# K's exponentials and their signals by half, one PSUM bank each, in the sequence stage

### Which function is being tuned?

```python
# x: (32, 512, 256); one sequence stage, then a block of attention and MLP over selected tokens
k = jnp.einsum('btc,oc->bto', xk, Wk)        # xk, xv, xr: x mixed with x shifted by one token
v = jnp.einsum('btc,oc->bto', xv, Wv)
r = jnp.einsum('btc,oc->bto', xr, Wr)
sr = jax.nn.sigmoid(r)
def step(carry, kv):                          # over the 512 tokens, per channel
    a, b = carry
    kt, vt = kv
    eku = jnp.exp(u + kt)
    out = (a + eku * vt) / (b + eku)
    ek = jnp.exp(kt)
    return ((a * ew + ek * vt, b * ew + ek), out)
...
x = _layernorm(x + einsum('btc,oc->bto', sr * wkv_out, Wo))
x = _layernorm(x + ffn(x))                    # 63 tokens of each sequence by router weight
```

### What does the change do?

The projection of K signals after each half (two matmuls into one bank) in place of once; ScalarE takes both exponentials of the first half, then both of the second; VectorE's scan of a half waits for that half alone. V and R keep one signal each.

```diff
                         for c in range(CC):
                             rhs = xm[s.par][:, m, :] if c == 0 else xc[s.k][:, c, :]
                             last = mm(bank[:, o, :], wa[:, m, c, o * P:(o + 1) * P], rhs, start=(c == 0), stop=(c == CC - 1))
-                    last.then_inc(ready, 1)
+                        if m == 0 or o == CC - 1:
+                            last.then_inc(ready, 1)
...
             def exp_k_of(s):
-                act.wait_ge(k_ready, s.n + 1)
                 if s.had(1):
                     act.wait_ge(ekv_done, s.n)
-                a.activation(ek[:, :, :], psK[:, :, :], ACT.Exp).then_inc(ek_done, 1)
-
-                a.activation(psK[:, :, :], psK[:, :, :], ACT.Exp).then_inc(ekp_done, 1)
+                for c in range(CC):
+                    act.wait_ge(k_ready, CC * s.n + c + 1)
+                    a.activation(ek[:, c, :], psK[:, c, :], ACT.Exp).then_inc(ek_done, 1)
+
+                    a.activation(psK[:, c, :], psK[:, c, :], ACT.Exp).then_inc(ekp_done, 1)
...
             def den_scan_of(s):
 
-                dve.wait_ge(ekp_done, s.n + 1)
                 if s.had(3):
 
                     dve.wait_ge(aggr_done, s.n - 2)
                 for c in range(CC):
+                    dve.wait_ge(ekp_done, CC * s.n + c + 1)
                     last = v.tensor_tensor_scan(bb[:, c, 1:T], ewb[:, c, 0:T - 1], psK[:, c, 0:T - 1], 0.0, ALU.mult, ALU.add)
                 last.then_inc(scan_b_done, 1)
...
                 dve.wait_ge(v_ready, s.n + 1)
-                dve.wait_ge(ek_done, s.n + 1)
+                dve.wait_ge(ek_done, CC * (s.n + 1))
                 v.tensor_tensor(psV[:, :, :], ek[:, :, :], psV[:, :, :], ALU.mult).then_inc(ekv_done, 1)
```

### What did one profiled run look like?

How to read it: one execution, slowest core, us unless ns; L and a number is a source line. 1 busy time by engine, 2 the same in 40 slices (tenths; PEclk the granted TensorE clock), 3 DMA queues, 4 the chain that set the end, 5 groups by cost and what they waited for, 6 DMA issues and landing times. The chain is left out here.

```text
span 879.4 us, 12742 instructions
## 1 busy us (share of the span) xinstructions
PE 786.2 (89%) x4264; PEld 532.1 (61%) x4264; DVE 695.7 (79%) x1328; ACT 496.0 (56%) x906; POOL 511.0 (58%) x463
## 2 busy tenths in 40 slices
PE   7999999999999999987759996577999998799983
PEld 5456565656565655543436564356787776799982
DVE  5878989999989899999998885587567665257773
ACT  2566878787878786755525754553346776422110
POOL 1668787878787878655655777543356553201223
PEclk8999999999999999989979998786789999999996
DMA  7030323231314231222203112221011110000001
GB/s 209 2 119 25 118 62 113 66 119 60 119 60 118 60 119 61 63 77 70 81 22 108 42 32 83 91 91 31 13 32 50 37 60 3 1 1 13 25 25 37
DMA packets 37333, 55.34 MB, mean 63 GB/s; under 512 B 3361, under 2 KB 26529, under 8 KB 37281
## 3 DMA queue, kind: packets, MB, share of 16 engines
q1 hardware_dynamic: 34464, 46.28, 17.0%
q0 software_dynamic: 2816, 8.39, 3.1%
HBM read 35.78 MB, written 18.87 MB: 62 GB/s over the span
## 5 line engine op out<-in xcount | busy, mean ns | idle before, releaser
L749 PE MATMUL ps<-arena,wa 128*128 128x512 f32 x768 | 347.3, 609 | 19.1 <-DVE arena L1410 9.6
L749 PEld LDWEIGHTS ps<-arena,wa 128*128 128x128 f32 x768 | 149.1, 196 | 198.6 <-issue 184.0
L564 POOL TENSOR_TENSOR arena<-arena 128x1024 f32<-128x1024 f32 x32 | 76.3, 2384 | 101.5 <-issue 72.9
L763 PE MATMUL ps<-wa,arena 128*128 128x256 f32 x512 | 133.6, 384 | 0.0
L548 POOL TENSOR_TENSOR arena<-arena 128x512 f32<-128x512 f32 x93 | 119.7, 1316 | 6.1 <-ACT arena L1105 6.1
L555 POOL TENSOR_TENSOR arena<-arena 128x1024 f32<-128x1024 f32 x32 | 75.7, 2364 | 29.4 <-ACT arena L1092 29.4
L763 PEld LDWEIGHTS ps<-wa,arena 128*128 128x128 f32 x512 | 88.6, 193 | 6.8
L1396 DVE TENSOR_TENSOR_SCAN arena<-ewb,ps 128x511 f32<-128x511 f32 x64 | 74.5, 1205 | 15.8 <-ACT ps L1078 14.0
L1447 DVE CUSTOM_DVE_ANT_0 arena<-arena,rwb 128x256 f32<-128x256 f32 x128 | 80.5, 682 | 0.0
L1423 DVE TENSOR_TENSOR_SCAN arena<-ewb,ps 128x511 f32<-128x511 f32 x64 | 74.1, 1199 | 0.0
L1125 ACT ACTIVATE arena<-arena 128x256 f32<-128x256 f32 x128 | 66.0, 589 | 0.0
(11 more groups left out here) (214 smaller groups left out, 1509.4 us busy)
## 6 DMA issues: line engine op xcount, KB each, us to landing
arena<-x_chan SPq DMA_DIRECT2D x32, 512.0 KB, 4.2
out<-arena SPq DMA_DIRECT2D x32, 512.0 KB, 3.2
arena<-x_chan SPq DMA_DIRECT2D x64, 127.8 KB, 3.2
wa<-w_attn SPq DMA_DIRECT2D x1, 1024.0 KB, 7.4
wa<-w_up SPq DMA_DIRECT2D x1, 1024.0 KB, 6.3
wa<-w_down SPq DMA_DIRECT2D x1, 1024.0 KB, 5.4
wqk<-w_qk SPq DMA_DIRECT2D x1, 512.0 KB, 4.7
wv<-w_v SPq DMA_DIRECT2D x1, 256.0 KB, 5.0
```

Source lines behind the costliest of these rows:

```text
L564: g.tensor_tensor(gg[s.par][:, :, :], num[s.par][:, :, :], ld[s.par][:, :, :], ALU.mult).then_inc(g_ready, 1)
L749: last = mm(bank[:, o, :], wa[:, m, c, o * P:(o + 1) * P], rhs, start=(c == 0), stop=(c == CC - 1))
L763: last = mm(psY[:, j, :], gg[s.par][:, c, tokens], wa[:, 3, c, :], start=False, stop=(c == CC - 1))
```

### How fast was the old version?

| | |
|---|---|
| median of 3 runs | 875.18 us (874.09 to 877.45) |
| the profiled execution: its own time, its span | 881.16 us, 879.4 us |
| mean granted TensorE clock | 0.943 |
| TensorE matmul busy (4264) | 786.2 us, 89% |
| VectorE busy (1328) | 695.7 us, 79% |
| ScalarE busy (906) | 496.0 us, 56% |
| GpSimd busy (463) | 511.0 us, 58% |
| idle of TensorE before the projections, all | 19.1 us |
| idle of ScalarE before K's first exponential | 41.8 us, ended by the projection |

### What was predicted before the run?

The prediction took TensorE to bound the even part (65 to 335 us) and VectorE 375 to 475 us. With 0 to 1 us gained at the start and 0 to 1 us lost where VectorE bounds, the sum was zero: 875.2 us, between 872.0 and 878.5.

### What happened to the run time?

New time over old: 1.0066, so slower.

The changed kernel takes 882.25 us (880.08 to 885.95, 6 runs) against 875.09 us (874.09 to 877.45, 6 runs) for the kernel before: the ratio is 1.0066, with a 95% interval of 1.0036 to 1.0096. It is slower by about 6 to 7 us. That lies outside the forecast range of 872.0 to 878.5 us.

A forecast was written before the change was run, and what follows sets the result against it.

The forecast's parts named there:

- TensorE bounds the even part and wins nothing: Sequence stage, 65 to 335 us: TensorE is busy 270.00 of 270.00 us, waits for nothing, so gains nothing.
- VectorE's part: Even period: the first scan can be released over a microsecond sooner, but VectorE can win only its 0.20 us wait.
- ScalarE pays about 0.35 us more a period, and that this is hidden: K's exponentials: four of one bank for two of two, about 0.35 us more in each of 32 periods, hidden.
- at the start up to 1 us is gained and mostly waited out again: First periods: the scan's gain is waited out before the clamp, which waits for R; 0 to 1 us gained.
- where VectorE bounds, GpSimd comes 0.2 us later and costs 0 to 1 us: From 375 to 475 us, about five longer periods: GpSimd's work comes 0.2 us later, 0 to 1 us lost.
- The rival on the other side: Later GpSimd additions block one more 1.48 us dot product in each of five long periods: 7.4 us, 882.6 us; chance 0.07.

### Why was the prediction wrong?

**The main cause.** The change lets ScalarE begin K's exponentials before the projection of K is complete. ScalarE's reciprocal, and behind it GpSimd's gate product (numerator times reciprocal), come earlier against VectorE's list (just ahead of the 30th period the gate product leads VectorE's clamp by 5.63 us, 4.78 before), and in the period of sequence 30, at about 500 us, GpSimd's difference (x less the shifted x) and its gate product now run into VectorE's one-hots (comparisons for the selection) and dot products (with the router weights), which in the kernel before they missed by under half a us. VectorE loses 6.4 us there (one-hots 3.36 us in place of 1.98, dot products 6.60 in place of 1.62), TensorE waits 4.5 us, and works on at a lower granted clock (0.59 over 10 us). By the last period of the stage the changed kernel lagged by 11.1 us in the traces; the medians differ by 7, and what takes the rest back in the second stage is open. With GpSimd held back by 0.47 and 1.69 us in that one period, the changed kernel took 874.04 us, a ratio of 0.9967 (0.9939 to 0.9994) to the kernel before, and the same two waits of GpSimd left the kernel before at 1.0003. With the early start alone taken away the kernel took 877.91 us, a ratio of 0.9982. These runs show the cause: the early start, by way of the meetings in that one period. How much of it is one-hots, dot products, TensorE's wait or its clock was not separated. One pair speaks less clearly: with the gate product ordered behind the dot products from sequence 20 on, the changed kernel took 859.36 us and the kernel before 852.83, still 6.5 us apart, with four times each.

**That TensorE bounds the even part and wins nothing: right.** TensorE is busy for 270.00 of 270.00 us in both, and the clamp stands 0.02 us apart over twenty periods. Only the size of VectorE's part was off. Its scan was said to win no more than its wait of 0.20 us, and it came 0.61 us earlier, since the dot product ahead of it was held up less by GpSimd's difference (0.74 us in place of 1.18). That was the first sign that the change moves GpSimd against VectorE: VectorE's busy time from 65 to 335 us fell from 246.75 to 238.10 us.

**That ScalarE pays about 0.35 us more a period, and that this is hidden: hidden it is, but the size was too large.** The start was 0.56 us earlier, as ScalarE was busy until then. The four instructions overlap: from the start of the first exponential to that of the reciprocal the changed kernel takes 1.99 us in an even period, 1.87 before, so 0.12 us more. With the four kept and the early start taken away, nothing was lost, as said above.

**That at the start up to 1 us is gained and mostly waited out again: not refuted.** In the first periods VectorE's waits for K's exponentials fall from 9.8 to 1.9 us, and its waits for R at the clamp rise from 4.4 to 9.1 us. The first clamp is 1.72 us earlier, the second only 0.02 us (39.54 and 39.56 us). Other executions with the same start have the second clamp at 38.89 and 39.31 us in the order of the kernel before, and at 38.49 and 40.96 us in that of the changed one, so a gain of a microsecond could not be seen. VectorE's waits from 10 to 65 us (what waited, for what: us in total, times, longest), first two lines of the changed kernel, then two of the kernel before:

```profile
DVE arena L1420 <- ACT ps L1084: 9.1, 3, 3.2
DVE arena L1398 <- ACT ps L1080: 1.9, 2, 1.4
```

```profile
DVE arena L1396 <- ACT ps L1078: 9.8, 4, 4.1
DVE arena L1418 <- ACT ps L1082: 4.4, 3, 2.6
```

**That where VectorE bounds, GpSimd comes 0.2 us later and costs 0 to 1 us: this step failed.** The sign was wrong: GpSimd comes earlier, and the loss is 7 us. The forecast gave no working for its 0.2 us later; it left out here that the exponentials start earlier, though it counted that start for ScalarE. Where VectorE bounds, the gate product moves the more: at one place it comes at 360.11 us, 361.58 in the kernel before, with VectorE itself only 0.51 us earlier, and catches the last dot product of the group, which takes 2.57 us in place of 0.42:

```profile
360.11 2.61 POOL L564 TENSOR_TENSOR arena<-arena 128x1024 f32<-128x1024 f32 x1 [2.84 <-issue]
...
360.43 2.57 DVE L1449 CUSTOM_DVE_ANT_0 arena<-arena,rwb 128x256 f32<-128x256 f32 x1
```

This delay alone cost nothing in the end, since the changed kernel with GpSimd held back at sequence 30 alone has it too and was not slower. It was also not looked up how near the two engines already pass each other: the margins of 0.26 us (one-hots) and about 0.3 us (dot products) at sequence 30 stood in the trace of the kernel before. A shift of either sign by more than such a margin is no small term.

**The rival on the other side** had the right kind of loss: dot products blocked by later additions of GpSimd, one more of 1.48 us in each of five long periods, 882.6 us. That this is close to the measured 882.25 is luck. GpSimd came earlier and not later, and the place was another. The long periods from 375 to 475 us already had their meetings before and hardly changed (groups of four of 5.8 to 6.3 us, 6.1 to 6.8 before); the loss came from one period behind them, by the one-hots and four dot products at once, and by what TensorE lost after it. It was given a chance of only 0.07.

### What carries over to other kernels?

When a change moves one engine's work in time, look in the trace for the places where VectorE and GpSimd pass each other closely, and write down the margins: a signal that comes a microsecond earlier off the critical path can push one engine's instruction into the other's. Price such a meeting by a blocked group and by what the stalled engine behind it loses, its clock as well. Where a meeting does harm, an explicit wait that orders the two can be worth more than a faster producer: here GpSimd's gate product, made to wait for VectorE's dot products from sequence 20 on, brought the kernel before from 878.34 to 852.83 us.

### What did the runs show of the hardware beyond that?

VectorE and GpSimd alternated in the meeting at sequence 30. Of four dot products the first was held until the gate product ended (2.36 us in place of 0.42). The other three, beside a run of three GpSimd additions, did not wait for the whole run: one was let in per addition, at 1.48 us in place of 0.42, while the three additions took 4.29 us in place of 3.75. So each meeting cost VectorE 1.06 us and GpSimd 0.2, and here the engine with the shorter instructions paid the more.

Two windows of the changed kernel behind the stall:

```profile
520.00:525.00 5.00, 5.00 (x16) 3.68 (x17) 3.33 (x15) 1.60 (x4) 2.30 (x2) 0.50 0.43 133
525.00:530.00 5.00, 5.00 (x9) 2.11 (x8) 3.49 (x15) 1.98 (x4) 0.00 (x0) 0.67 0.00 0
```

TensorE's granted clock fell to 0.50 (1.2 GHz) after the 4.5 us in which it had nothing to run, and it was 1.00 again from 530 to 540 us. The trace of the changed kernel with the scan waiting for both halves shows the same (4.54 us of waiting, then 0.50 from 520 to 525 us). That the wait brought the lower clock is only the order of events in these two: in the kernel before the clock was 0.79 from 480 to 485 us, with TensorE busy all of the time there. The 24 projection matmuls in that stretch took 13.41 us in place of 10.55, 2.9 us behind a stall of 4.5.
